# A graph kernel's second layer: attention logits as extra columns of the base products, in three parts, with Gram products opening the stage

### What is the reference?

```python
W = jnp.einsum('rb,bio->rio', w_rel_coef, w_bases)      # 32 relations from 8 bases
xr = jnp.einsum('ni,rio->nro', x, W)
src_r = xr[edge_src, edge_rel]
dst_r = xr[edge_dst, edge_rel]
score = (src_r + dst_r) @ att_l_w[0]
score = jnp.where(score >= 0, score, SLOPE * score)
m = segment_max(score, edge_dst)
ex = jnp.exp(score - m[edge_dst])
e = ex / segment_sum(ex, edge_dst)[edge_dst]
accum = segment_sum(e[:, None] * src_r, edge_dst)
ft = accum * norm + w_bias + x @ w_loop
mu = jnp.mean(ft, axis=0); var = jnp.mean((ft - mu) ** 2, axis=0)
ft = bn_gamma * (ft - mu) / jnp.sqrt(var + EPS) + bn_beta
x = layernorm(x + relu(ft))
```

### Which lines change?

The eight attention columns (`base_att`) are copied behind the bases, so that one row's product has 1,032 columns and is made as 384, 384 and 264 columns into three banks, two rows in flight (six banks). The separate attention products (`scores`) and their PSUM bank go; VectorE adds the destinations' part row by row (128x8), and picks and sums a turn's logits in the next turn. The weights of a piece begin and end one turn later, so that `SUMS_AT` moves by a turn: 3 groups (46, 47, 48) are left for after the last turn instead of 1. The Gram accumulator shares a bank with the other two. At the start, the small product of the carried logits and turn 0's Gram products come before the first rows are turned, and the first base products no longer wait for the scans of `opening`.

```diff
@@ -39,7 +39,7 @@
 XM = 4
 CLEAR_FROM = 20
 FIRST_STEP = 24
-OPENING = 3
+CARRIED = 2
 BEHIND = 5
 STEP_EVERY = 2
 EARLY_STEPS = (NG - FIRST_STEP) // STEP_EVERY + 1
@@ -526,7 +526,7 @@
     plan, g = {}, 0
     for i in range(NG + 1):
         most = 1 if i < PIECE_ENDS[-4] else 2 if i < NG else NG
-        ready = [k for k in range(g, NG) if PIECE_ENDS[piece_of(k)] <= i][:most]
+        ready = [k for k in range(g, NG) if PIECE_ENDS[piece_of(k)] < i or i == NG][:most]
         if ready:
             plan[i], g = tuple(ready), ready[-1] + 1
     return plan
@@ -1258,7 +1258,7 @@
 
         ends = sb("gathered", [P, 4, G, D])
         ends_t = sb("gathered_t", [P, 2, G * P])
-        bases_sb = sb("bases_sb", [D, BASES * D])
+        bases_sb = sb("bases_sb", [D, BASES * D + BASES])
         by_t = sb("carried_by_t", [P, P])
         sel = sb("sel", [P, 2, G, BASES])
         even = sb("even", [P, 2, D])
@@ -1282,17 +1282,15 @@
         xg = sb("xg", [P, 2, CH, D + 1])
 
         ps_t = ps("ps_t", [P, G * P])
-        ps_p = ps("ps_p", [P, 2, 2, BASES // 2, D])
-        ps_s = ps("ps_s", [P, 512])
-        ps_g = ps("ps_g", [P, 512])
+        ps_p = ps("ps_p", [P, 2, 3, 512])
         ps_x = ps("ps_x", [P, 512])
-        ps_xd, ps_dd = ps_x[:, 0:D], ps_x[:, D:2 * D + 1]
-
-        fetched, turned, turned_sb, scored, score_done, begun, row_done = (
-            sems("fetched", 4), *(sems(n) for n in ("turned", "turned_sb", "scored", "score_done", "begun",
-                                                    "row_done")))
-        based = [sems(f"based{h}_") for h in range(2)]
-        p_free = [sems(f"p_free{h}_") for h in range(2)]
+        ps_xd, ps_dd, ps_g = ps_x[:, 0:D], ps_x[:, D:2 * D + 1], ps_x[:, 2 * D + 1:3 * D + 2]
+        ps_o = ps_p[:, 1, 2, :]
+
+        fetched, turned, turned_sb, score_done, begun, row_done = (
+            sems("fetched", 4), *(sems(n) for n in ("turned", "turned_sb", "score_done", "begun", "row_done")))
+        based = [sems(f"based{h}_") for h in range(3)]
+        p_free = [sems(f"p_free{h}_") for h in range(3)]
         x_in, grammed = sems("x_in"), sems("grammed")
         xd_in, used, masked, kept = (sems(n, 4) for n in ("xd_in", "used", "masked", "kept"))
         s_bases, by_turned, by_sb, l_carried, s_dve, s_ones, summed, s_grown, s_exp, s_weights = (sem(n) for n in (
@@ -1301,6 +1299,10 @@
             "mine", "all", "part", "part_exp", "scaled", "carried", "head", "fix", "stats", "sent"))
         block = c.enter_context(nc.Block())
         fix4 = NG % 4
+        part_of = [0, 3 * D, 6 * D, BASES * D + BASES]
+
+        def product(j, b):
+            return ps_p[:, j % 2, b // 3, b % 3 * D:(b % 3 + 1) * D]
 
         def turn_of(g):
             return rows[:, 1 + G * g:1 + G * g + G, :]
@@ -1363,7 +1365,7 @@
                 sp.wait_ge(summed, G * (g + 1))
                 sp.dma_start(m["sums_table"][:, 1 + G * g:1 + G * g + G, :], turn_of(g)).then_inc(kept[g % 4], 16)
 
-            sp.dma_start(bases_sb[:, :].rearrange("i (b o) -> i b o", b=BASES),
+            sp.dma_start(bases_sb[:, 0:BASES * D].rearrange("i (b o) -> i b o", b=BASES),
                          m["w_bases"].rearrange("b i o -> i b o")).then_inc(s_bases, 16)
             for i in range(NG + 3):
                 if i < NG:
@@ -1387,22 +1389,18 @@
                     last = nc.tensor.transpose(ps_t[:, j * P:(j + 1) * P], ends[:, i % 4, j, :], ident[:, :])
                 last.then_inc(turned[i % 2], 1)
 
-            def scores(i):
-                pe.wait_ge(turned_sb[i % 2], i // 2 + 1)
-                if i > 0:
-                    pe.wait_ge(score_done[(i - 1) % 2], (i - 1) // 2 + 1)
-                for j in range(G):
-                    last = mm(ps_s[:, j * BASES:(j + 1) * BASES], ends_t[:, i % 2, j * P:(j + 1) * P],
-                              m["base_att"][:, :], start=True, stop=True)
-                last.then_inc(scored[i % 2], 1)
-
             def by_bases(i, j):
                 n = i * (G // 2) + j // 2
-                for half in range(2):
+                if j == 0:
+                    pe.wait_ge(turned_sb[i % 2], i // 2 + 1)
+                for k in range(3):
                     if n > 0:
-                        pe.wait_ge(p_free[half][j % 2], n)
-                    mm(ps_p[:, j % 2, half, :, :], ends_t[:, i % 2, j * P:(j + 1) * P],
-                       bases_sb[:, half * 512:(half + 1) * 512], start=True, stop=True).then_inc(based[half][j % 2], 1)
+                        pe.wait_ge(p_free[k][j % 2], n)
+                    elif j == 1 and k == 2:
+                        pe.wait_ge(s_dve, CARRIED)
+                    a, b = part_of[k], part_of[k + 1]
+                    mm(ps_p[:, j % 2, k, 0:b - a], ends_t[:, i % 2, j * P:(j + 1) * P], bases_sb[:, a:b],
+                       start=True, stop=True).then_inc(based[k][j % 2], 1)
 
             def add(out, lhs_t, rhs):
                 return mm(out, lhs_t, rhs, start=False, stop=False, skip_group_check=True)
@@ -1412,7 +1410,7 @@
                 if j == 0:
                     pe.wait_ge(x_in[s], 16 * (i // 2 + 1))
                 for k in (2 * j, 2 * j + 1):
-                    last = add(ps_g[:, 0:D + 1], xg[0:np, s, k, 0:D], xg[0:np, s, k, :])
+                    last = add(ps_g, xg[0:np, s, k, 0:D], xg[0:np, s, k, :])
                 if j == G - 1:
                     last.then_inc(grammed[s], 1)
 
@@ -1426,37 +1424,36 @@
                 last.then_inc(used[s4], 1)
 
             def zeros(start):
-                for out in (ps_g[:, 0:D + 1], ps_x[:, 0:2 * D + 1]):
-                    last = mm(out, ident[:, :], rows[:, 0, 0:1].to_broadcast([P, out.shape[-1]]), start=start,
-                              stop=not start, skip_group_check=True)
-                return last
+                out = ps_x[:, 0:3 * D + 2]
+                return mm(out, ident[:, :], rows[:, 0, 0:1].to_broadcast([P, 3 * D + 2]), start=start,
+                          stop=not start, skip_group_check=True)
 
             def gather_parts(n):
                 pe.wait_ge(s_mine, n + 1)
                 for q in range(2):
-                    last = nc.tensor.transpose(ps_s[:, q * P:(q + 1) * P], mine[:, n, q:q + 1].to_broadcast([P, P]),
+                    last = nc.tensor.transpose(ps_t[:, q * P:(q + 1) * P], mine[:, n, q:q + 1].to_broadcast([P, P]),
                                                ident[:, :])
                 last.then_inc(s_all, 1)
 
-            nc.tensor.transpose(ps_s[:, 2 * P:3 * P], m["carried_by"][:, :], ident[:, :]).then_inc(by_turned, 1)
+            nc.tensor.transpose(ps_o[:, 0:P], m["carried_by"][:, :], ident[:, :]).then_inc(by_turned, 1)
             zeros(True)
+            pe.wait_ge(by_sb, 1)
+            mm(ps_o[:, P:P + BASES], by_t[:, :], m["logits_fix"][:, :], start=True, stop=True)\
+                .then_inc(l_carried, 1)
+            pe.wait_ge(s_ones, 1)
+            for j in range(G):
+                gram(0, j)
             turn_rows(0)
-            pe.wait_ge(by_sb, 1)
-            mm(ps_s[:, 3 * P:3 * P + BASES], by_t[:, :], m["logits_fix"][:, :], start=True, stop=True)\
-                .then_inc(l_carried, 1)
             pe.wait_ge(s_bases, 16)
-            pe.wait_ge(s_ones, 1)
             for i in range(NG):
-                if i == 0:
-                    pe.wait_ge(s_dve, OPENING)
-                scores(i)
                 for g in SUMS_AT.get(i - 2, ()):
                     products(g)
                 for j in range(G):
                     if j == G // 2 and i + 1 < NG:
                         turn_rows(i + 1)
                     by_bases(i, j)
-                    gram(i, j)
+                    if i > 0:
+                        gram(i, j)
             for g in SUMS_AT.get(NG - 2, ()):
                 products(g)
             gather_parts(0)
@@ -1464,7 +1461,7 @@
             for g in SUMS_AT.get(NG - 1, ()) + SUMS_AT.get(NG, ()):
                 products(g)
             pe.wait_ge(s_scaled, 1)
-            mm(ps_s[:, 3 * P:4 * P], m["carried_by"][:, :], tail[:, :], start=True, stop=True).then_inc(s_carried, 1)
+            mm(ps_t[:, 3 * P:4 * P], m["carried_by"][:, :], tail[:, :], start=True, stop=True).then_inc(s_carried, 1)
             products(NG, 1)
             zeros(False).then_inc(s_stats, 1)
 
@@ -1473,7 +1470,7 @@
             def turned_out(i):
                 act.wait_ge(turned[i % 2], i // 2 + 1)
                 if i >= 2:
-                    act.wait_ge(based[1][1], (i - 1) * (G // 2))
+                    act.wait_ge(based[2][1], (i - 1) * (G // 2))
                 nc.scalar.activation(ends_t[:, i % 2, :], ps_t[:, :], ACT.Copy).then_inc(turned_sb[i % 2], 1)
 
             def begin(i, j):
@@ -1481,8 +1478,8 @@
                 act.wait_ge(based[0][j % 2], n + 1)
                 if n > 0:
                     act.wait_ge(row_done[j % 2], n)
```

(92 more changed lines are left out.)

### What does the profiler show before the change?

The page is one execution under the profiler, slowest core; times in us unless marked ns, Lnnn a source line. Parts: engine busy times, 40 slices in busy tenths (PEclk is TensorE's granted clock), DMA queues, the critical chain, the costliest instruction groups (busy, mean ns, idle before and its releaser), DMA issues. The chain is left out here.

```text
span 1781.1 us, 27251 instructions
## 1 busy us (share of the span) xinstructions
PE 1393.6 (78%) x7121; PEld 1009.1 (57%) x7121; DVE 1346.1 (76%) x5582; ACT 851.5 (48%) x2253; POOL 1107.8 (62%) x1198
## 2 busy tenths in 40 slices
PE   1778877877885773853999999999999858788772
PEld 0555555655663663742666666666666536666561
DVE  6477768577677977942787878888788939898983
ACT  2476666444454652630333333333333316777774
POOL 3767766777777777775446666666666534544440
PEclk9887787899987555555999999999999968888886
DMA  3667678767754983632344444444434326788872
GB/s 102 207 206 235 206 223 251 251 209 220 233 185 151 292 287 105 209 134 70 83 120 119 125 132 131 121 123 133 132 110 141 124 110 226 266 270 264 267 252 87
DMA packets 215600, 316.64 MB, mean 178 GB/s; under 512 B 27002, under 2 KB 131782, under 8 KB 215472
## 3 DMA queue, kind: packets, MB, share of 16 engines
q1 hardware_dynamic: 169496, 207.29, 37.6%
q0 software_dynamic: 31488, 56.69, 12.1%
q10 hardware_dynamic: 14488, 51.22, 7.2%
HBM read 168.82 MB, written 154.13 MB: 181 GB/s over the span
## 5 line engine op out<-in xcount | busy, mean ns | idle before, releaser
L674 POOL DMA_INDIRECT gathered_f<-in_x,gather_idx x392 | 374.1, 954 | 164.3 <-issue 111.8
L1404 PE MATMUL ps_p_g<-bases_sb_g,gathered_t_g 128*128 128x512 f32 x784 | 374.8, 599 | 1.4 <-DVE odd_g L1633 0.9
L1633 DVE SCALAR_TENSOR_TENSOR even_g<-ps_p_g,coef,even_g 128x128 f32<-128x128 f32 x588 | 201.5, 343 | 107.6 <-ACT odd_g L1485 107.0
L1317 POOL DMA_INDIRECT delta_table<-rows,scatter_idx x197 | 198.4, 1007 | 120.5 <-DVE rows L1628 67.0
L1332 POOL DMA_INDIRECT gathered_g<-x_table,gather_idx x196 | 188.9, 964 | 119.7 <-PE ps_t_g L1387 61.7
L2010 POOL TENSOR_TENSOR rows<-rows,a_all_o 128x256 f32<-128x256 f32 x196 | 140.7, 751 | 178.1 <-DMA rows<-delta_table 154.7
L683 POOL DMA_INDIRECT x_table<-rows,scatter_idx x197 | 201.3, 1022 | 65.7 <-issue 62.2
L1484 ACT ACTIVATE even_g<-ps_p_g,coef 128x128 f32<-128x128 f32 x196 | 72.1, 368 | 323.5 <-PE ps_p_g L1404 302.6
L1633 DVE SCALAR_TENSOR_TENSOR odd_g<-ps_p_g,coef,odd_g 128x128 f32<-128x128 f32 x588 | 199.6, 340 | 0.0
L1404 PEld LDWEIGHTS ps_p_g<-bases_sb_g,gathered_t_g 128*128 128x128 f32 x784 | 133.5, 192 | 99.9 <-issue 87.1
L1408 PEld LDWEIGHTS ps_g_g<-xg_g 128*128 128x128 f32 (+1 forms) x784 | 118.8, 192 | 94.8 <-issue 93.8
(11 more groups left out here) (353 smaller groups left out, 2985.7 us busy)
## 6 DMA issues: line engine op xcount, KB each, us to landing
sums_table<-rows SPq DMA_DIRECT2D x98, 256.0 KB, 4.9
xin_f<-in_x SPq DMA_DIRECT2D x48, 512.0 KB, 4.1
x_table<-xin_f ACTq DMA_DIRECT2D x48, 512.0 KB
delta_table<-rows SPq DMA_DIRECT2D x48, 512.0 KB
xg_g<-x_table SPq DMA_DIRECT2D x48, 512.0 KB
rows<-x_table SPq DMA_DIRECT2D x48, 512.0 KB, 4.8
rows<-delta_table SPq DMA_DIRECT2D x48, 512.0 KB, 6.5
out<-rows ACTq DMA_DIRECT2D x48, 512.0 KB, 6.4
```

Source lines behind the costliest of these rows:

```text
L674: nc.gpsimd.indirect_dma_start(out=ends[:, s, e, j, :], out_offset=None, in_=m["x"][:, :], in_offset=bass.IndirectOffsetOnAxis(ap=gather_i ...
L1317: nc.gpsimd.indirect_dma_start(out=m["delta_table"][:, :], out_offset=bass.IndirectOffsetOnAxis(ap=scatter_idx[:, col:col + 1], axis=0), i ...
L1404: mm(ps_p[:, j % 2, half, :, :], ends_t[:, i % 2, j * P:(j + 1) * P], bases_sb[:, half * 512:(half + 1) * 512], start=True, stop=True).the ...
L1633: return stt(out, ps_p[:, j % 2, b // 4, b % 4, :], coef[:, t, b:b + 1], out, ALU.mult, ALU.add)
```

### What were the times without the change?

| | |
|---|---|
| time, median of 3 runs | 1784.62 us (1781.64 to 1787.77) |
| profiled execution, its own time | 1782.81 us |
| its span | 1781.1 us |
| TensorE busy | 1393.6 us, 78% |
| VectorE busy | 1346.1 us, 76% |
| ScalarE busy | 851.5 us, 48% |
| GpSimd busy | 1107.8 us, 62% |
| stage of the second layer's edges | about 819 to 1440 us |

### What was expected?

TensorE was taken to set the pace of the second layer's edge stage. Turns -35, opening -6, end +4 and piece ends +4 sum to -33 us, from 1784.6 to about 1751 us, range 1737 to 1766.

### Faster or slower?

Faster: a run takes 1.5% less time than it did.

The changed kernel takes 1757.63 us, median of 4 runs (1747.69 to 1761.17), against 1783.13 us of the kernel before in the same runs: a ratio of 0.9851, 95% interval 0.9824 to 0.9878, or about 25.5 us less. Its profiled execution took 1755.36 us with a span of 1753.5 us.

The account below looks back on a forecast made before the run.

Parts of the forecast that it names:

- The turns: Second layer's edge stage: a turn loses 0.81 us to attention products; net 0.71 x 49 = 35 us gone.
- The 0.10 us: TensorE's turn: estimated cost of 1,032 columns instead of 1,024 and two more passes a row, 0.10 us a turn.
- VectorE's lumps at the piece ends: Around the piece ends, where VectorE's work comes in lumps: 4 us added.
- the rival that the prediction named with 1792 us: Four small PSUM reads each cost VectorE a full wait, making it the bound; turn stays 11.8 us; slower outcome 0.04.
- The opening: Stage start: base products follow the turning without waiting for scans, first Gram products fill the gather wait; 6 us gained.
- The end: After the last turn: two more scatter groups cost GpSimd 10 us, VectorE's rows end some 6 us earlier; about 4 us more.

### Why was the prediction right in direction and size, and where it missed?

**The main cause.** The second layer's edge stage is bound by TensorE (busy for 411.9 of 420 us in its middle, 415.4 before), and each turn of four rows had four attention products of 8 columns on it. Riding as eight more columns of products that are made anyway, they cost next to nothing, and the steady turn fell from 11.77 to 10.95 us, 0.82 us in each of 48 turns, 39 us before what was given back. Two kernels show it from both sides: the kernel before with only these products left out has a turn of 11.00 us and takes 1754.54 us (ratio to the kernel before 0.9813, 0.9775 to 0.9852), and the changed kernel with the eight columns as a product of their own has a turn of 11.77 us and takes 1787.78 us, against 1786.34 us of the kernel before in the same runs. The 0.05 us between 11.00 and 10.95 is left open.

**The turns: right, somewhat small.** The prediction took 0.81 us for the attention products and gave 0.10 us back for eight more columns and two more passes, 35 us in all. The 0.10 us is the term that was too large: the turn shortened by 0.82 us, 39 us in all. Four of the attention products are eight passes and took 0.81 us, 0.10 us a pass, although a pass of 512 columns took only 0.43 us. The Trainium skill ("TensorE: Matmul & The Clock Gate", section "LDWEIGHTS (loading the stationary operand)") gives the weight load as the number of weight columns divided by 1.2 in nanoseconds, which makes an estimated 107 ns for 128 columns. The measured 0.10 us is near that; that such a narrow pass lasts as long as its weight load is argued from this, and no run changed the load. Two more passes a row, 384, 384 and 264 columns instead of 512 and 512, cost next to nothing: a row's products and Gram products take 2.18 us (964.71 to 966.89) where they took 2.17. The row of the kernel before in TensorE's timeline:

```profile
1002.79 1.88 PE L1404 MATMUL ps_p_g<-bases_sb_g,gathered_t_g 128*128 128x512 f32 x4
1004.51 0.61 PE L1408 MATMUL ps_g_g<-xg_g 128*128 128x129 f32 x4
1004.96 1.88 PE L1404 MATMUL ps_p_g<-bases_sb_g,gathered_t_g 128*128 128x512 f32 x4
```

**VectorE's lumps at the piece ends: right, in part by luck.** The prediction added 4 us and gave no working for it. A lump is the run of small VectorE operations that make the softmax weights of a piece. Over five piece ends the turns took 5.0 us more than steady ones before (12.75 us or a little more each, less 11.77) and 8.8 us more in the changed kernel (two turns a piece, of about 11.75 and 11.93 us, less 10.95): 3.8 us. VectorE did not become the bound of a steady turn, the rival that the prediction named with 1792 us (by the prediction's own terms, 1784.6 + 4 + 4 - 6, it comes to about 1787; the opening's gain was left out of it): the four small reads of PSUM a turn took 0.15 us each by the record, overlapped with the operations around them, and VectorE still waited 64.8 us for ScalarE in the stage. The TensorE timeline of one such place, its last column naming who it waited for:

```profile
1063.97 0.46 PE L1406 MATMUL ps_x_g<-delta_g,xd_g 128*128 128x128 f32 x2 [0.56 <-ACT delta_g L1493]
...
1076.20 0.46 PE L1406 MATMUL ps_x_g<-delta_g,xd_g 128*128 128x128 f32 x2 [1.03 <-ACT delta_g L1493]
```

TensorE waits for ScalarE's masks of rows that VectorE had summed late. In the kernel before with only the attention products of 48 turns left out, the turn is as short but the lumps stand in their old place, and the five piece ends cost 11.5 us, 6.5 more than before. So the 4 us held for the changed kernel, which pays for a lump in two turns of about 0.8 and 1.0 us, and not for a shorter turn as such; what makes the difference was not tested.

**The opening: right, a little large.** The prediction held that the stage's first products need no longer wait for VectorE's scans and that the first Gram products fill the wait for the gathered rows: 6 us. With the new opening alone the kernel before took 1779.73 us against 1786.34, and the stage was 4.9 us shorter. A part of the gain is lost because the Gram products placed first wait for their own load, in the changed kernel until 831.39, run at a granted clock of 0.50 (1.2 GHz), and let the turning of the first rows begin only at 834.96, 9.7 us after the stage's start instead of 8.8.

**The end: the step that failed.** The prediction held that two more groups of scatters cost GpSimd 10 us, of which 6 came back since VectorE would be done sooner, and put the end at 4 us more. With nothing but the sums planned one turn later the kernel before took 1796.93 us (ratio 1.006, 1.0038 to 1.0082), and the stage grew by 10.8 us. In the changed kernel the stretch from the last base product to the last copy grew from 25.0 to 40.6 us; in return the turns were rid of two groups' products, about 3.6 us (a turn with one group's products takes 10.95 us, one without 9.16), so the end cost 12.0 us net. The forecast looked at one engine and asked only how much work it has. Two things were missed:

- VectorE was not done sooner for GpSimd's purpose. The weights of the last two pieces and the first exchange between partitions come ahead of the first sum, and GpSimd waited 7.8 us for it, up to 1393.6.
- Scatters did not set the end, though they were close behind. With eight of the twelve left out the end stayed at 40.9 us, GpSimd waiting 6.94 us for stores instead. The seven stores of sums stand in one queue behind a load for group 48, the load waits for a buffer that TensorE frees by its products of group 44, and in program order those come after the second exchange, at 1398.1. With these products ahead of the exchanges, scatters still left out, the end was 32.8 us. With all scatters kept, GpSimd was done at 1408.8, so with the products' order alone changed the gather could start at about 1409.1 instead of 1410.8, an estimated gain of some 2 us.

The queue and GpSimd's last gather in the kernel before, where the stores did not hold the gather:

```profile
1417.56 10.53 SPq L1364 DMA_DIRECT2D sums_table<-rows  x5
...
1433.70 0.99 POOL L1341 DMA_INDIRECT head_g<-sums_table,head_idx  x1 [0.30 <-issue]
```

The queue's loads ahead of the stores in the changed kernel (start, length), and their wait for TensorE, 1376 to 1416 (us in total, times, longest):

```profile
1379.53 23.04 SPq L1362 DMA_DIRECT2D xd_g<-xd_kept  x3
```

```profile
SPq L1362 <- PE ps_x_g L1406: 35.5, 3, 20.6
```

And three stretches of its end (stretch, length, busy PE, PEld, DVE, ACT, POOL, granted clock, DMA share, GB/s):

```profile
1381.00:1398.00 17.00, 0.98 (x5) 0.38 (x3) 14.06 (x58) 3.33 (x14) 6.91 (x8) 0.57 0.14 46
1398.00:1403.00 5.00, 4.91 (x23) 4.91 (x24) 2.77 (x9) 0.74 (x3) 3.78 (x5) 0.50 0.09 31
1404.00:1410.00 6.00, 6.00 (x56) 6.00 (x55) 0.00 (x0) 0.00 (x0) 3.88 (x4) 1.00 1.01 366
```

The queue waited 35.5 us for TensorE in three waits. TensorE was all but idle for 17 us (0.98 us busy), at a granted clock of 0.57 there and of 0.50 (1.2 GHz) in the 5 us behind. The eight products of group 44 began at 1398.57 and followed each other at 0.43 us, where later ones at clock 1.00 take 0.22 us, and the stores went out behind them, at 1402.61. So by an estimate from these two spacings the lower clock held the stores for 1.7 us. The kernel before has the same pace of 0.43 us behind its second exchange, but there no store waited for it.

**The sum.** Forecast 33 us less, measured 25.5 by the medians and 27.8 by the stage in the two profiles. The turns gave 4 us more than forecast, the opening gave 1 less, and the end took 7 us more by the moved plan alone (10.8 against 4) or 8 more in the changed kernel (12.0 against 4). That makes 28 to 29. A loss that the forecast did not have stands in the last turn of the changed kernel, in TensorE's timeline:

```profile
1368.77 0.71 PE L1406 MATMUL ps_x_g<-xg_g 106*128 106x129 f32 x4 [1.85 <-DMA xg_g<-x_table]
1369.32 3.34 PE L1402 MATMUL ps_p_g<-bases_sb_g,gathered_t_g 128*128 128x384 f32 x6
...
1373.18 1.90 PE L1402 MATMUL ps_p_g<-bases_sb_g,gathered_t_g 128*128 128x384 f32 x6
```

TensorE waits 1.85 us for a load of node rows, 0.17 us in the kernel before, and the six passes behind it take 3.34 us, at a granted clock of 0.55 from 1369.3 to 1372.6, instead of 1.90. In both kernels this load was issued about 15.5 us before the product that needs it began (1353.29, and 1391.93 for a product at 1407.62), so shorter turns leave less time for it; no run moved the load, and this cause is argued. The 2 us between the stage and the medians are left open: code outside the stage alone varied by more.

### What carries over to other kernels?

Where TensorE is the bound, count its passes as well as its columns: here a pass of 8 columns took 0.10 us and one of 512 columns 0.43 us, and the eight columns were nearly free behind a wide product with the same weights. When work is moved past the end of a loop, follow every queue in program order there, and not only the engine that gets more work: a store behind a load that waits for a buffer waits with it, here for most of 23.0 us. Shortening the bound engine's turn lets lumps on the next engine show, so what is removed is not all gained: 0.77 us less in each of 48 turns is 37 us, and the kernel with nothing else changed took 32 us less.

### What did the runs show of the hardware that was not expected?

- Splitting a row's products from two to three, six passes instead of four, cost TensorE about 0.01 us a row (2.18 against 2.17), where 0.025 was forecast for the two passes and the eight columns together.
- Unchanged code ahead of the stage took between 819.3 and 829.0 us in the profiles of the eight kernels here, one profile each, a spread of more than a third of the gain measured here. Parts of a few us could be told only from their own start within one stage.
